# Seams between stages: statistics and sums moved into the next stage, router logits in column groups, early gathers, fewer clears

## The chip, the cores and the metric

One core of one Trainium2 chip runs the whole kernel in one launch. The metric is the device time of that execution in microseconds, lower is better. Engines are called PE (TensorE; PEld is its weight load), DVE (VectorE), ACT (ScalarE), POOL (GpSimd) and SP (SyncE, which only issues DMAs here).

## What is computed

Four layers over a residual stream X of 2048 tokens of 256 channels, float32; the tokens are 4 sequences of 512. Each layer takes the layer norm of X and adds its result to X:

```python
def _layernorm(x, axis=-1, eps=1e-05):
    m = jnp.mean(x, axis=axis, keepdims=True)
    v = jnp.var(x, axis=axis, keepdims=True)
    return (x - m) / jnp.sqrt(v + eps)
```

1. Causal attention, 32 heads of 8 channels, 8 key/value heads, rotary position.
2. Experts "m0": a sigmoid router picks 2 of 8 experts (inner size 640), whose outputs are added with weights; two shared experts serve every token.
3. A recurrent layer (RWKV6): token mixing with the token before, low-rank mixing weights, a data-dependent decay, a state per head, a gate, an output projection.
4. Experts "m1": a softmax router picks 2 of 16 experts (inner size 176), plus shared experts of inner size 352.

```python
def _swiglu(t, wa, wb, wo):
    h = jax.nn.silu(t @ wa.T) * (t @ wb.T)
    return h @ wo.T
```

## The kernel before

X stays in SBUF as 16 tiles of 128 tokens. The program is a sequence of blocks; each engine has its own instruction list in a block, semaphores order them, and all engines meet in a barrier where a block ends.

**Semaphores.** A `Shop` allocates a stage's tiles and semaphores. When the stage ends its `clear` (L65, L66) clears its semaphores and holds a barrier: 15 times in the program. `raise_all` (L69 to L73) adds 1 to each semaphore of a new stage from SP's queue, then holds a barrier.

**Layer norms.** `layer_norm_stats` is a block of its own ahead of each layer: 16 `bn_aggr` on DVE over half statistics that the stage before left (`bn_stats`), then variance plus epsilon, a square root on ACT, a reciprocal on DVE. In the third (ln2), SP loads the recurrent layer's mixing weights and POOL clears a tile (`load_first`, `zero_mixes`).

**Attention** runs 32 groups (a sequence and a key/value head each) in one block. The hand-written list `SLOT` gives the steps of one slot in order, each with a delay in groups: S scores (L522, L524 masks), whose maximum DVE takes (L451), E scores transposed (L538) and exponentiated by ACT (L479), M the transposition of the maxima (L566) that POOL has prepared (L435), L and MR the DMA of them and back, T, C, V, O, N, P the remaining transpositions, causal cuts, values (L554) and normalization. PE's queue is in order.

**Experts, first block** (`moe_shared_and_routing`, "m0s" and "m1s"). DVE normalizes X to xn (L768), SP stores xn to DRAM and loads the shared weights (L732 to L748, shared down at L736), PE transposes xn tile by tile (L939) into one of two banks, ACT copies each out, and PE takes the router logits (L947): per tile two matmuls that have the 128 tokens as rows and the 8 or 16 experts as columns, all in `ybank[0]`. From them DVE picks two experts per token and gives every pair a row in expert order; POOL scatters token numbers to these rows (L761, 32 indirect DMAs) and they are read back as the lists `token` and `row`. The last row of `token` is ready at `row_made` 3. PE, ACT and DVE meanwhile run the shared experts (L966, L975). DVE's routing chain is spread between its shared work.

**Experts, second block** (`moe_routed`, "m0r" and "m1r"; 39 tiles of 128 rows in m0). POOL gathers xn rows for a tile (L1053, four tiles ahead), PE transposes (L1156), up and gate (L1168), transposes h (L1177), down (L1188), POOL scatters y rows to DRAM (L1063). When all scatters have landed SP loads for each of the 16 token tiles the pair of y rows (L1042, eight buffers), DVE adds weight times row to X (L1127, 32 instructions) and, in m0, takes `bn_stats` (L1135). In m1 SP stores X to the output.

**Recurrent layer** (`rwkv`). POOL clears the state tiles (L1388 to L1391). For each of the 4 sequences DVE makes xn (L1467), PE transposes it into `xs`, DVE takes dx (L1473) and the mixed inputs (L1478, L1490); PE runs the low-rank products, ACT moves them out (L1631; Tanh, later Exp for the decay); then a level-wise scan (L1529 DVE, L1433 POOL, L1808 PE) and the output.

The order of the program: ln0, attention, ln1, m0s, m0r, ln2, rwkv, ln3, m1s, m1r. Stages of the profiled execution in us: groups 85 to 404, output projection 405 to 438, ln1 439 to 441, m0s 444 to 682, m0r 684 to 1005 with its sums from 986, ln2 1007 to 1013, rwkv 1016 to 1375, ln3 1376 to 1378, m1s 1381 to 1480, m1r 1482 to 1644.

Of the kernel before, what the change touches and what calls it, by code (L numbers as in the profile page):

```python
# [7 lines left out]
P = 128  # L8
# [31 lines left out]
UP = 1  # L40


class Shop:
# [113 lines left out]
def attention_projections(nc, X, W, consts, ln, heads, values):  # L157
# [10 lines left out]
    with ExitStack() as stack:  # L168
# [135 lines left out]
SLOT = [("E", 0, 0), ("T", 0, 6), ("S", 0, 2), ("E", 1, 0), ("C", 3, -1), ("S", 1, 2), ("E", 2, 0), ("M", 0, 1), ("L", 0, 5), ("L", 1, 4),  # L304
# [367 lines left out]

def moe_shared_and_routing(nc, m, X, W, consts, ln, route, loads):
# [5 lines left out]
    with ExitStack() as stack:  # L679
# [7 lines left out]
        silu = sb("silu", [P, 2, 512])  # L687
        scores = sb("scores", [P, TILES, E])
# [28 lines left out]
        names = ["xn_made", "x_turned", "XT_made", "logits", "tables", "scored", "topped", "chosen", "ranked",  # L717
                 "totals", "prefix", "placed", "row_init", "rows_put", "rows_back", "row_made", "expert_made",
# [37 lines left out]
        def _(pool):  # L756
            pool.wait_ge(s["row_init"], UP + 16)
            pool.wait_ge(s["placed"], UP + PLACED)
            for k in range(2):
                for T in range(TILES):  # L760
                    pool.indirect_dma_start(  # L761
                        out=d["rows"], out_offset=bass.IndirectOffsetOnAxis(position[:, k, T:T + 1], 0),
                        in_=rows[:, k, T:T + 1], in_offset=None).then_inc(s["rows_put"], 16)

        @block.vector
        def _(dve):
            for T in range(TILES):
                dve.tensor_scalar(xn[:, T, :], X[:, T, :], mean_var[:, T, 0:1], rstd[:, T:T + 1],  # L768
                                  ALU.subtract, ALU.mult).then_inc(s["xn_made"], 1)
            logits = ybank[0][:, 0:TILES * E].rearrange("p (t e) -> p t e", e=E)  # L770
            wide = [P, TILES, E]
            if m.softmax:
                dve.wait_ge(s["logits"], UP + TILES)
                dve.tensor_reduce(small[:, 0, :], logits, AX_X, ALU.max).then_inc(s["scored"], 1)
                dve.wait_ge(s["scored"], UP + 1)
                dve.tensor_tensor(rank[:], logits, small[:, 0, :].unsqueeze(2).to_broadcast(wide),
# [9 lines left out]
            else:  # L786


                dve.wait_ge(s["logits"], UP + TILES)
                dve.tensor_scalar(rank[:], logits, -88.0, None, ALU.max).then_inc(s["scored"], 1)  # L790
# [93 lines left out]
            dve.wait_ge(s["x_turned"], UP + TILES)  # L884
# [47 lines left out]
        def _(pe):  # L932
            for T in range(TILES + 1):
                if T < TILES:
                    pe.wait_ge(s["xn_made"], UP + T + 1)
                    if T >= 2:
                        pe.wait_ge(s["XT_made"], UP + T - 1)
                    for c in range(DC):
                        mm = pe.transpose(tbank[T % 2][:, c * P:(c + 1) * P], xn[:, T, c * P:(c + 1) * P],  # L939
                                          ident[:])  # L940
                    mm.then_inc(s["x_turned"], 1)
                if T == 0:
                    pe.wait_ge(W["router_loaded"], 16)
                if T:
                    pe.wait_ge(s["XT_made"], UP + T)
                    for c in range(DC):
# [1169 lines left out]
```

## Time and profile before

| what | value |
|---|---|
| median of three runs | 1646.93 us (1646.79 to 1650.57) |
| the profiled execution | 1645.96 us |
| its span in the trace | 1644.2 us, granted PE clock 0.916 |
| busy | PE 1375.5 us, DVE 746.0, ACT 474.3, POOL 463.4 |

The span runs from the first to the last instruction in the trace; the rest of the execution's time, 1.76 us, lies around it. Positions below are microseconds from the span's start. The granted clock is TensorE's, as a share of 2.4 GHz; 0.50 is its level of 1.2 GHz. A row names the line of the kernel, the engine, the operation, what it writes and reads, and in brackets how long the engine had been idle before and what released it. "PEq", "SPq" and so on are the engines' queues (sequencers).

### The profile page before, as it was taken

How to read it: one execution, taken by the hardware profiler on the slowest of the kernel's cores; microseconds unless marked ns; L12 is line 12 of the kernel's file. 1: busy time of each engine (PE TensorE's matmuls, PEld its weight loads, DVE VectorE, ACT ScalarE, POOL GpSimd, SP SyncE). 2: the span in 40 equal slices, each digit the busy share in tenths (PEclk: the TensorE clock that was granted, in tenths of full speed). 3: DMA queues.
4: the chain of work that ended last, by engine and by line, in shares of the span. 5: the costliest groups of instructions: out<-in, count | busy, mean ns of one | idle time of the engine just before them, and what ended most of it. 6: DMA issues, size and time to landing. Idle time of an engine off the chain costs nothing. (4 is left out here: it accounts for less than half of the span.)

```text
span 1644.2 us, 22832 instructions
## 1 busy us (share of the span) xinstructions
PE 1375.5 (84%) x7040; PEld 872.2 (53%) x7041; DVE 746.0 (45%) x1763; ACT 474.3 (29%) x1011; POOL 463.4 (28%) x609
## 2 busy tenths in 40 slices
PE   4499999998599999699999980978787865888993
PEld 2255555554466645466666650455555564455662
DVE  6767777773531111022222225285858563522224
ACT  2346666665120111021122111303030301103331
POOL 0023333332006000122222211233333321345772
PEclk9769999998879999899999995999999975899996
DMA  2122222220191000201111115200000003302235
GB/s 102 25 57 65 54 59 54 52 46 3 42 407 43 1 0 0 67 26 38 38 35 35 38 39 184 97 1 1 1 0 1 1 1 99 71 1 77 96 96 185
DMA packets 48269, 92.07 MB, mean 56 GB/s; under 512 B 12700, under 2 KB 25180, under 8 KB 46044
## 3 DMA queue, kind: packets, MB, share of 16 engines
q1 hardware_dynamic: 37884, 68.46, 13.3%
q0 software_dynamic: 10304, 22.59, 4.5%
q8 instruction: 43, 0.70, 0.2%
q14 instruction: 38, 0.31, 0.1%
HBM read 69.05 MB, written 21.97 MB: 55 GB/s over the span
## 5 line engine op out<-in xcount | busy, mean ns | idle before, releaser
L451 DVE TENSOR_REDUCE attn_neg<-attn_bank_s 128x1 f32<-128x384 f32 (+3 forms) x352 | 208.1, 637 | 92.7 <-PE attn_bank_s L524 83.9
L479 ACT ACTIVATE attn_PT<-attn_bank_e 128x512 f32<-128x512 f32 (+1 forms) x352 | 180.6, 564 | 99.4 <-PE attn_bank_e L538 89.0
L1168 PE MATMUL m0r_gu<-m0w_up,m0r_xgT 128*128 x468 | 176.5, 527 | 0.0
L522 PE MATMUL attn_bank_s<-attn_KT,attn_QT 72*128 72x384 bf16 (+3 forms) x512 | 143.6, 315 | 5.7 <-DMA attn_KT<-attn_q 5.7
L966 PE MATMUL m0s_gu<-m0s_XT,m_w_shared_gu 128*128 (+1 forms) x320 | 140.8, 601 | 0.0
L538 PE MATMUL attn_bank_e<-attn_QT,attn_KT 75*128 75x256 bf16 (+3 forms) x512 | 128.4, 305 | 0.7 <-ACT attn_PT L479 0.3
L1168 PEld LDWEIGHTS m0r_gu<-m0w_up,m0r_xgT 128*128 128x128 f32 x468 | 86.9, 192 | 78.2 <-issue 76.2
L419 POOL TENSOR_SCALAR_AFFINE_SELECT attn_PT<-attn_PT 128x512 f32<-128x512 f32 x128 | 81.5, 637 | 157.7 <-ACT attn_PT L479 157.7
L1118 DVE TENSOR_TENSOR m0r_h<-m0r_silu,m0r_gu 128x640 f32<-128x640 f32 x39 | 32.0, 821 | 186.3 <-ACT m0r_silu L1092 186.3
L524 PE MATMUL attn_bank_s<-maskq,identb 128*128 128x128 bf16 x512 | 104.0, 228 | 0.0
L966 PEld LDWEIGHTS m0s_gu<-m0s_XT,m_w_shared_gu 128*128 128x128 f32 x320 | 61.6, 193 | 76.0 <-issue 75.8
L1063 POOL DMA_INDIRECT m_y<-m0r_y,m_row x39 | 38.4, 984 | 208.4 <-ACT m0r_y L1100 208.4
L1808 PE MATMUL rwkv_bank<-rwkv_R,rwkv_K 128*128 128x128 f32 x448 | 71.2, 314 | 28.3 <-DVE rwkv_K L1529 28.2
L554 PE MATMUL attn_bank_o<-attn_PT,attn_values 128*32 128x512 f32 (+3 forms) x1024 | 90.6, 448 | 0.9 <-ACT attn_PT L479 0.7
L1808 PEld LDWEIGHTS rwkv_bank<-rwkv_R,rwkv_K 128*128 128x128 f32 x448 | 63.4, 219 | 37.5 <-issue 37.2
L1053 POOL DMA_INDIRECT m0r_xg<-m_xn,m_token x39 | 37.6, 964 | 159.3 <-POOLq L73 146.8
L1433 POOL TENSOR_TENSOR rwkv_R<-rwkv_R,rwkv_tot 64x256 f32<-64x256 f32 x56 | 47.2, 848 | 111.9 <-PE rwkv_bank L1808 111.1
L522 PEld LDWEIGHTS attn_bank_s<-attn_KT,attn_QT 72*128 72x128 bf16 x512 | 51.5, 101 | 46.4 <-DVE attn_neg L451 34.3
L975 PE MATMUL m0s_ybank<-m_w_shared_d,m0s_work 128*128 128x256 f32 x320 | 70.1, 380 | 6.0 <-DVE m0s_work L877 6.0
L929 ACT ACTIVATE m0s_silu<-m0s_gu 128x512 f32<-128x512 f32 x40 | 23.9, 597 | 172.3 <-PE m0s_gu L966 172.3
L877 DVE TENSOR_TENSOR m0s_work<-m0s_silu,m0s_gu 128x512 f32<-128x512 f32 x40 | 27.5, 687 | 100.4 <-ACT m0s_silu L929 100.4
L1092 ACT ACTIVATE m0r_silu<-m0r_gu 128x640 f32<-128x640 f32 x39 | 27.5, 704 | 155.0 <-PE m0r_gu L1168 155.0
(282 smaller groups left out, 2440.1 us busy)
## 6 DMA issues: line engine op xcount, KB each, us to landing
m0w_up<-m_up SPq DMA_DIRECT2D x8, 1280.0 KB, 17.1
attn_QT<-attn_q SPq DMA_DIRECT2D x48, 192.0 KB
m1w_up<-m_up SPq DMA_DIRECT2D x4, 1408.0 KB, 13.1
m0r_pair<-m_y SPq DMA_DIRECT2D x16, 256.0 KB, 3.6
m1r_pair<-m_y SPq DMA_DIRECT2D x16, 256.0 KB, 4.1
attn_q<-attn_SQ SPq DMA_DIRECT2D x16, 240.0 KB, 2.4
m_w_down_early<-m_down SPq DMA_DIRECT2D x4, 768.0 KB, 26.5
m_w_down_early<-m_down SPq DMA_DIRECT2D x4, 704.0 KB
```

The costliest lines, as they stand in the source:

```text
L419: pool.affine_select(diagonal, diagonal, [[0, REP], [1, P]], ALU.is_ge, zero, base=0, channel_multiplier=-1).then_inc(s["p_masked"], 1)
L451: dve.tensor_reduce(neg[:, g % 2].rearrange("p (a i) -> p a i", i=ST)[:, a0:a1, i], by_head(bank_s[at % BANKS_S], a1 - a0, (i + 1) * P), A ...
L479: act.activation(PT[:, (ST * g + j) % PTS, a0 * width:a1 * width], bank_e[at % BANKS_E][:, 0:(a1 - a0) * width], ACT.Exp, scale=SCALE).the ...
L522: pe.matmul(bank[:, at0:at0 + width], QT[0:STACK, m % RING, a, half, i * P:(i + 1) * P], KT[0:STACK, m % RING, half, 0:width], start=True, ...
L524: mm = pe.matmul(bank[:, at0 + width - P:at0 + width], identb[:], maskq[:], start=False, stop=True)
L538: mm = pe.matmul(bank[:, at0:at0 + width], KT[:, m % RING, half, j * P:(j + 1) * P], QT[:, m % RING, a, half, j * P:S], start=True, stop=True)
L554: mm = pe.matmul(bank_o[32 * a:32 * a + 32, n * P:S], values[:, g, n, :], PT[:, (ST * g + n) % PTS, a * width:(a + 1) * width], start=n == ...
L966: mm = pe.matmul(gu[0:n, 2 * (c % 2) + half, :], wgu[:, dc, col:col + n], rhs, start=dc == 0, stop=dc == DC - 1)
L975: mm = pe.matmul(ybank[t % 2][:, 0:D], hT[0:n, c, t * P:(t + 1) * P], wd[0:n, c, :], start=c == 0, stop=c == NS - 1)
L1168: mm = pe.matmul(gu[:, i, 0:n], xgT[:, u % 2, c * P:(c + 1) * P], W["up"][:, bass.ds(e, 1), c, col:col + n].rearrange("p a n -> p (a n)"), ...
L1433: pool.tensor_tensor(v, v, block_totals(tot, bottom, 64, q, n, 0, h), ALU.mult).then_inc(s["rr_made"], 1)
L1808: mm = pe.matmul(bank[:, t * P:(t + 1) * P], K[:, q, t * P:(t + 1) * P], right, start=True, stop=True)
```

## The change

- `clear` only notes the semaphores; they are cleared, with a barrier, once more than 64 have gathered (that is at the end of m0s, at the end of rwkv) and at the program's end.
- `raise_all` spreads its increments over the five engines.
- ln1, ln2 and ln3 are no blocks any more. m0s and m1s begin with the aggregations, square root and reciprocal; rwkv does them batch by batch.
- In `SLOT` the entry ("S", 2, 2) moves ahead of ("M", 0, 1), both L entries and ("MR", 0, 1). It is PE's order that changes.
- xn is transposed by pairs of tiles into a full bank (8 copies by ACT). The router's weights are padded to 32 columns; the logits are eight matmuls with 32 output rows, 512 tokens wide, sequence b in rows 32b of `ybank[0]`, then one ACT copy and four transposes to `ybank[1]`.
- POOL issues the first four gathers of the routed block at the end of the first block's list, after `row_made` 3.
- m0's last sums go to rwkv: SP loads the pairs of sequence 0, the mixing weights, then the pairs of sequences 1 to 3, then the rest. DVE does `combine(0)` first, `combine(1)` before dx of sequence 0, `combine(2)` after its mixed inputs, `combine(3)` after the second mix; a second square root on ACT stands after sequence 0's Tanh.
- m1's last sums: for tiles 2, 5, 8, 11 and 13 ACT scales the pair in place and POOL adds it to X; DVE keeps the other 11.

```diff
@@ Shop, raise_all
     def clear(self):
-        self.nc.clear_and_free_semaphores(self.sems)
-        self.nc.all_engine_barrier()
+        RETIRED.extend(self.sems)
+        if len(RETIRED) > 64:
+            self.nc.clear_and_free_semaphores(RETIRED)
+            self.nc.all_engine_barrier()
+            RETIRED.clear()
 def raise_all(nc, sems):
-    for sem in sems:
-        nc.sync.sem_inc(sem, UP)
+    engines = (nc.sync, nc.gpsimd, nc.scalar, nc.vector, nc.tensor)
+    for i, sem in enumerate(sems):
+        engines[i % len(engines)].sem_inc(sem, UP)
     nc.all_engine_barrier()
@@ SLOT
-SLOT = [("E", 0, 0), ("T", 0, 6), ("S", 0, 2), ("E", 1, 0), ("C", 3, -1), ("S", 1, 2), ("E", 2, 0), ("M", 0, 1), ("L", 0, 5), ("L", 1, 4),
-        ("MR", 0, 1), ("S", 2, 2), ("E", 3, 0), ("C", 0, 0), ("S", 3, 2), ("E", 4, 0), ("V", 2, -1), ("V", 3, -1), ("O", 0, -1),
+SLOT = [("E", 0, 0), ("T", 0, 6), ("S", 0, 2), ("E", 1, 0), ("C", 3, -1), ("S", 1, 2), ("E", 2, 0), ("S", 2, 2), ("M", 0, 1), ("L", 0, 5), ("L", 1, 4),
+        ("MR", 0, 1), ("E", 3, 0), ("C", 0, 0), ("S", 3, 2), ("E", 4, 0), ("V", 2, -1), ("V", 3, -1), ("O", 0, -1),
@@ new
+def pair_of(y, T):
+    return y[2 * T * P:2 * (T + 1) * P, :].rearrange("(p k) n -> p (k n)", k=2)
+def gather(pool, route, d, j):
+    pool.indirect_dma_start(out=route["xg"][:, j % AHEAD, :], out_offset=None, in_=d["xn"],
+                            in_offset=bass.IndirectOffsetOnAxis(route["token"][:, j:j + 1], 0)
+                            ).then_inc(route["gathered"][j % AHEAD], 16)
@@ moe_shared_and_routing
+            pool.wait_ge(s["row_made"], UP + 3)
+            for j in range(AHEAD):
+                gather(pool, route, d, j)
...
             for T in range(TILES):
+                dve.bn_aggr(mean_var[:, T, :], ln["halves"][:, T, :]).then_inc(s["aggr_made"], 1)
...
-            for T in range(TILES):
-                act.wait_ge(s["x_turned"], UP + T + 1)
-                act.activation(XT[:, :, T * P:(T + 1) * P],
-                               tbank[T % 2][:, 0:D].rearrange("p (c n) -> p c n", c=DC),
+            act.wait_ge(s["veps_made"], UP + 1)
+            act.activation(root[:], veps[:], ACT.Sqrt).then_inc(s["root_made"], 1)
+            for i in range(TILES // 2):
+                act.wait_ge(s["x_turned"], UP + i + 1)
+                act.activation(XT[:, :, 2 * i * P:2 * (i + 1) * P], tbank[i % 2][:].rearrange("p (c n) -> p c n", c=DC),
                                ACT.Copy).then_inc(s["XT_made"], 1)
+            act.wait_ge(s["by_expert"], UP + 1)
+            act.activation(lT[:], ybank[0][:], ACT.Copy).then_inc(s["lT_made"], 1)
...
-                    for c in range(DC):
-                        mm = pe.matmul(ybank[0][:, (T - 1) * E:T * E], XT[:, c, (T - 1) * P:T * P],
-                                       W["router"][:, c, :], start=c == 0, stop=c == DC - 1)
...
+            for c in range(DC):
+                for b in range(B):
+                    mm = pe.matmul(ybank[0][32 * b:32 * b + 32, :], W["router"][:, c, :], XT[:, c, b * S:(b + 1) * S],
+                                   start=c == 0, stop=c == DC - 1, skip_group_check=True)
+            mm.then_inc(s["by_expert"], 1)
+            pe.wait_ge(s["lT_made"], UP + 1)
+            for t in range(ST):
+                mm = pe.transpose(ybank[1][:, t * P:(t + 1) * P], lT[:, t * P:(t + 1) * P], ident[:])
@@ moe_routed
+            if out_view is not None:
+                for i, T in enumerate(BY_POOL):
+                    for k in range(2):
+                        pool.wait_ge(s["scaled"], UP + 2 * i + k + 1)
...
+                        pool.tensor_tensor(X[:, T, :], pair[:, T % PAIRS, k * D:(k + 1) * D], X[:, T, :],
+                                           ALU.add).then_inc(s["summed_pool"], 1)
+            if out_view is not None:
+                for T in BY_POOL:
+                    loaded(act, T)
+                    for k in range(2):
+                        rows_k = pair[:, T % PAIRS, k * D:(k + 1) * D]
+                        act.activation(rows_k, rows_k, ACT.Copy, scale=route["weight"][:, T, k:k + 1]
+                                       ).then_inc(s["scaled"], 1)
@@ rwkv
+            pairs_of(0)
+            W["load_first"](sp)
+            for b in range(1, B):
+                pairs_of(b)
+            W["load_rest"](sp)
...
+            def combine(b):
+                tiles = range(ST * b, ST * (b + 1))
+                dve.wait_ge(paired[b], 16 * ST)
+                for k in range(2):
+                    for t, T in enumerate(tiles):
...
+                        dve.scalar_tensor_tensor(X[:, T, :], pair[T][:, k * D:(k + 1) * D], W["weight"][:, T, k:k + 1],
+                                                 X[:, T, :], ALU.mult, ALU.add).then_inc(summed, 1)
+                for t, T in enumerate(tiles):
...
+                    dve.bn_stats(in_halves[:, T, :], X[:, T, :]).then_inc(in_halved, 1)
+                for T in tiles:
...
+                    dve.bn_aggr(mean_var[:, T, :], in_halves[:, T, :]).then_inc(aggr_made, 1)
...
+                if b == 0:
+                    combine(1)
                 for t in range(ST):
                     read(dve, b, ("xT", t))
...
+                    if b == 0 and i == 1:
+                        combine(3)
+                        variances(1, B)
...
                 move(("dw1",), tw[:], S, ACT.Tanh, rows=slice(0, D_DECAY))
+                if b == 0:
+                    act.wait_ge(veps_made, 2)
+                    act.activation(root[:, ST:TILES], veps[:, ST:TILES], ACT.Sqrt).then_inc(root_made, 1)
```

## Rows read from the trace of the kernel before

**Rows 1.** Head of the page: busy time of each engine.

```profile
PE 1375.5 (84%) x7040; PEld 872.2 (53%) x7041; DVE 746.0 (45%) x1763; ACT 474.3 (29%) x1011; POOL 463.4 (28%) x609
```

**Rows 2.** Stretches: length, busy PE, PEld, DVE, ACT, POOL, PE clock, DMA share, GB/s.

```profile
981.00:1022.00 41.00, 0.00 (x0) 0.00 (x0) 20.16 (x68) 1.50 (x2) 7.51 (x7) 0.54 0.51 155
1390.00:1401.00 11.00, 11.00 (x58) 11.00 (x58) 0.00 (x0) 3.88 (x11) 0.00 (x0) 0.50 0.76 243
```

**Rows 3.** Groups by line, 437 to 445: count, ns min/mean/max, first to last start.

```profile
L65 POOLq DRAIN  x2: 58/64/71, 438.9 to 441.8; - x2
L66 SPq EVENT_SEMAPHORE  x2: 17/17/17, 439.3 to 442.1; - x2
L72 SPq EVENT_SEMAPHORE  x21: 17/17/17, 442.2 to 443.4; - x21
```

**Rows 4.** Waits of 100 to 380 (us, count, longest), then the timeline of one group.

```profile
PEld attn_bank_x L566 <- POOL attn_nm L435: 16.8, 29, 0.8
...
244.36 0.24 PE L566 MATMUL attn_bank_x<-identb,attn_nm 128*48 128x128 bf16 x1 [0.22 <-POOL attn_nm L435]
244.53 0.28 PE L522 MATMUL attn_bank_s<-attn_KT,attn_QT 72*128 72x256 bf16 x1
244.88 0.38 PE L538 MATMUL attn_bank_e<-attn_QT,attn_KT 75*128 75x512 bf16 x1
```

**Rows 5.** Timeline of the first expert layer's front; last, a DMA's time to landing.

```profile
443.73 5.26 DVE L768 TENSOR_SCALAR m0s_work<-X,mean_var,rstd 128x256 f32<-128x256 f32 x16 [2.41 <-PEq L73]
448.35 0.44 SPq L736 DMA_DIRECT2D m_w_shared_d<-m_shared_d  x1
463.92 9.72 PE L966 MATMUL m0s_gu<-m0s_XT,m_w_shared_gu 128*128 128x512 f32 x16
...
m_w_shared_d<-m_shared_d SPq DMA_DIRECT2D x1, 1280.0 KB, 12.7
```

**Rows 6.** Timeline of the second expert layer's front.

```profile
1381.17 5.25 DVE L768 TENSOR_SCALAR m1s_work<-X,mean_var,rstd 128x256 f32<-128x256 f32 x16 [3.12 <-PEq L73]
1401.79 0.42 DVE L774 TENSOR_REDUCE m1s_small<-m1s_ybank 128x16 f32<-128x256 f32 x1 [15.37 <-PE m1s_ybank L947]
```

**Rows 7.** Timeline of attention, value matmuls of 32 columns each.

```profile
248.08 1.06 PE L554 MATMUL attn_bank_o<-attn_PT,attn_values 128*32 128x512 f32 x8
```

**Rows 8.** Indirect DMAs and queue drains by line; then timeline and chain in m0r and m1r.

```profile
L761 POOL DMA_INDIRECT m_rows<-m0s_rows,m0s_position x32: 955/959/1142, 497.5 to 536.9; - x32
L679 POOLq DRAIN  x2: 17822/17825/17828, 522.7 to 1446.1; - x2
L1000 POOLq DRAIN  x2: 7627/8280/8932, 980.3 to 1619.3; - x2
...
980.58 0.96 POOL L1063 DMA_INDIRECT m_y<-m0r_y,m_row  x1 [3.01 <-ACT m0r_y L1100]
...
692.89 6.94 PE L1168 MATMUL m0r_gu<-m0w_up,m0r_xgT 128*128 x12
...
1487.81 2.23 PE m1r_gu L1168 x4
```

**Rows 9.** A DMA's time to landing, then the timeline of the recurrent stage's front.

```profile
m0r_pair<-m_y SPq DMA_DIRECT2D x16, 256.0 KB, 3.6
...
1015.74 3.55 POOL L1388 MEMSET rwkv_R<- 128x2048 f32 x2 [7.62 <-POOLq L73]
1021.59 1.38 DVE L1467 TENSOR_SCALAR rwkv_xn<-X,mean_var,rstd 128x256 f32<-128x256 f32 x4 [12.68 <-POOL rwkv_xs L1391]
1024.60 1.22 DVE L1473 TENSOR_TENSOR rwkv_dx<-rwkv_xs 128x1024 f32<-128x1024 f32 x1 [1.63 <-ACT rwkv_xs L1641]
1042.66 0.69 ACT L1631 ACTIVATE rwkv_xx<-rwkv_bank,rww_decay 128x512 f32<-128x512 f32 x1 [2.38 <-PE rwkv_bank L1706]
```

**Rows 10.** The chain's row of the last sums; POOL's adds in the scan by line.

```profile
1628.17 10.82 DVE X L1127 x27
...
L1433 POOL TENSOR_TENSOR rwkv_R<-rwkv_R,rwkv_tot x56: 614/842/1362, 1068.5 to 1334.6; 64x256 f32<-64x256 f32 x56
```

More of the change, by code:

```diff
@@ L40 @@
 UP = 1
+RETIRED = []
 class Shop:
@@ L1010, in moe_routed @@
         y = sb("y", [P, AHEAD, D])
-        pair = sb("pair", [P, PAIRS, 2 * D])
+        pair = sb("pair", [P, PAIRS, 2 * D]) if out_view is not None else None
         gu = ps("gu", [P, 3, 512])
@@ L1026, in moe_routed, with loaded @@
         block = stack.enter_context(nc.Block())
+        def loaded(eng, T):
+            eng.wait_ge(paired[T % PAIRS], 16 * (T // PAIRS + 1))
         def summed(eng, T):
-            eng.wait_ge(s["summed"], UP + min(2 * T + 3, 2 * TILES))
+            done = sum(t <= T for t in by_dve)
+            eng.wait_ge(s["summed"], UP + min(2 * done + 1, 2 * len(by_dve)))
+            by_pool = sum(t <= T for t in BY_POOL)
+            if by_pool:
+                eng.wait_ge(s["summed_pool"], UP + min(2 * by_pool + 1, 2 * len(BY_POOL)))
+        by_dve = [T for T in range(TILES) if T not in BY_POOL]
         @block.sync
@@ L1051, in _ @@
         def _(pool):
-            def gather(j):
-                pool.indirect_dma_start(out=xg[:, j % AHEAD, :], out_offset=None, in_=d["xn"],
-                                        in_offset=bass.IndirectOffsetOnAxis(route["token"][:, j:j + 1], 0)
-                                        ).then_inc(gathered[j % AHEAD], 16)
-            for j in range(AHEAD):
-                gather(j)
             for j in range(NT):
@@ L1215, in moe @@
         shop = Shop(nc, stack, m.tag + "_")
-        route = {"weight": shop.sb("weight", [P, TILES, 2]), "expert": shop.sb("expert", [P, m.NT], I32),
+        route = {"weight": W["weight"], "expert": shop.sb("expert", [P, m.NT], I32),
                  "row": shop.sb("row", [P, m.NT], I32), "token": shop.sb("token", [P, m.NT], I32)}
+        route["xg"] = shop.sb("xg", [P, AHEAD, D])
+        route["gathered"] = [shop.sem(f"gathered{i}") for i in range(AHEAD)]
         W["down_early"] = shop.sb("w_down_early", [m.rows, m.E, m.early, D])
@@ L1979, in program @@
                 attention(nc, X, W, consts, ln)
+        weights = [sb(f"m{i}_weight", [P, TILES, 2]) for i in range(2)]
         with ExitStack() as moe0_stack:
@@ L1983, in program @@
             W0 = {"up": up0, "up_loaded": sem("m0_up_loaded"), "up_loads": MOE0.E, "dram": dram["m0"],
-                  "down_src": d["m0_down"], "up_src": d["m0_up"]}
+                  "down_src": d["m0_down"], "up_src": d["m0_up"], "weight": weights[0]}
             if 1 in run:
-                layer_norm_stats(nc, X, "ln1", ln, ln["halves"] if 0 in run else None)
                 moe(nc, MOE0, X, W0, consts, ln)
@@ L1992, in program @@
             W1 = {"up": up1, "up_loaded": sem("m1_up_loaded"), "up_loads": 4, "dram": dram["m1"],
-                  "down_src": d["m1_down"]}
+                  "down_src": d["m1_down"], "weight": weights[1]}
             with ExitStack() as rw:
@@ L2037, in program @@
                     Wr["load_rest"] = load_rest
-                    layer_norm_stats(nc, X, "ln2", ln, ln["halves"] if 1 in run else None, meanwhile={"sync": load_first, "gpsimd": zero_mixes})
+                    Wr.update(load_first=load_first, zero_mixes=zero_mixes, weight=weights[0], y=dram["m0"]["y"])
                     rwkv(nc, X, Wr, consts, ln)
@@ L2043, in program @@
             if 3 in run:
-                layer_norm_stats(nc, X, "ln3", ln, ln["halves"] if 2 in run else None)
                 moe(nc, MOE1, X, W1, consts, ln, out_view)
```

164 lines of the change are left out of this document (105 added, 59 removed).

## Prediction

> **What bounds the kernel now.** I read the page first: its head line [rows 1] shows TensorE (PE) busy 84% of the span and no other engine above 45%. The chain of waits names PE almost everywhere, so the change can pay in two ways only: at the seams between stages, where PE does nothing, and where PE's own queue stands still inside a stage. The stretch tables show two such seams [rows 2]: from 981 to 1022 us PE has no instruction at all in 41 us while VectorE (DVE) is busy 20.16; in front of the second expert layer PE is busy all the time but at a granted clock of 0.50, its level of 1.2 GHz, on transposes and router matmuls. The small groups around one barrier [rows 3] give the price of clears and of semaphore raises, and attention's waits [rows 4] where PE's queue stands. The sum below is made against the profiled execution's own 1645.96 us (span 1644.2 and 1.76 around it); the median of the runs, 1646.93, lies 0.97 higher. A measurement of this kernel can tell about 0.3%, 5 us, from no change.
>
> **Clears, raises, blocks.** POOL's queue leaves the stage at 438.9, the clear is released at 439.3 [rows 3]: 0.4 for a clear and its barrier. The 21 raises take 1.2 us on SP's queue, 0.06 each; over five engines a fifth of it. In front of the groups this is worth three clears and 0.6 of raises: **-1.8**.
>
> **Attention's order.** In 29 groups PE's weight queue waits 16.8 us for POOL's L435 at L566 [rows 4], 0.58 each; the array itself stood 0.22 ahead of that matmul. The change puts score step 2 (244.53 to the next step at 244.88, 0.35) ahead of that wait. Its bank has been read by DVE earlier, so it can run there. If the array's idle time counts, a group gains 0.22; if the queue's, up to the whole 0.35, and I take 0.33 as the queue wait is longer than the step: 31 groups give **-10** (bounds 0, if what follows waits instead, and -13 with the final groups' waits).
>
> **Front of the first expert layer.** Two barriers, the norm's own block and a clear go: the block that made xn from 443.73 [rows 5] starts 4.1 us earlier, near 439.5, and SP's loads with it. The shared down weights were issued at 448.35 and took 12.7, so they land at 461.05 - 4.1 = 457.0. The router is done before that: in the slow case below it takes 15.9 us from the new start, 455.4. The first shared matmul then starts at 457.0 and not at 463.92: **-7.0** (6.8 to 7.8, as the store of xn or the weights are last).
>
> **Front of the second expert layer.** This front has no clear left but the recurrent stage's own; SP starts 4.4 earlier, and xn starts at 1378.75 and not 1381.17 [rows 6]. PE did 58 instructions in 11.00 us at clock 0.50 [rows 2], half 128-column transposes, half 16-column matmuls, 0.38 the pair, of which I give 0.30 to the transpose. After: 32 transposes 9.6, last copy 0.4, the router, a copy 0.6, four transposes 1.2. The router's eight 512-wide matmuls of 32 output rows are of the kind that attention ran eight of in 1.06 us at full clock [rows 7], 2.1 at half. Sum with xn's first tile: 1378.75 + 0.3 + 9.6 + 0.4 + 2.1 + 0.6 + 1.2 = 1392.9 against 1401.79: -8.9. If the clock rises during this stretch it is about 1389.6: -12.2. The stretch before never rose above 0.50; without the small matmuls PE is loaded more densely. I take **-9.5**, nearer to the measured clock.
> The Trainium skill ("TensorE: Matmul & The Clock Gate", section "Part 4: PE-mode transpose") says that full clock doesn't engage in transpose mode. By it this term would be -8.9 and the total 0.6 more; the trace agrees so far, as the stretch of transposes stayed at 0.50.
>
> **Early gathers.** POOL now issues four gathers at the end of the routing block, ahead of the block's exit. An indirect DMA costs POOL 0.96, and 32 of them took 39.4 us, 1.27 apart [rows 8]. Before, the exit of the first layer's block was at 682 and not held by POOL, the gathers ran in the next, and PE's first expert matmul came at 692.89. POOL's queue drain is what is new: behind the row scatters it lasted 17.8 us from 522.7 on and ended at 540.5, 2.7 after the last of them (536.9 + 0.95); it had cover from the shared experts, and at the new place that cover is gone. Gathers 682.4 to 687.2, drain to 689.9, clear and raises 1.0, ScalarE's table load and the first transposes 2.1: 693.05 against 692.9, **+0.4** with rounding of the start. In the second layer the gathers landed quickly and the first matmul chain ran at 1487.81, first matmul 1487.4; now the last gather ends at 1486.05, drain to 1488.7, raises 0.7, table and transposes 2.0: 1491.4, **+4.0**. Behind the expert layers' own y scatters the drain lasted 7.6 and 8.9 us [rows 8], ending 6.4 and 7.7 after the last scatter (980.3 + 7.6 = 987.9 against 981.5 in m0), with pair loads running. I take 2.7, since here too nothing else moves; 6.4 to 7.7 is the upper bound, +4 and +5 more.
>
> **Into the recurrent stage.** Before: sums, norm block, loads, then memsets 1015.74, xn 1021.59, dx 1024.60 [rows 9]. After: the last y scatter leaves POOL at 981.5 [rows 8] and the expert block ends with POOL's drain, 981.5 + 2.7 = 984.2; raises of 33 semaphores over five engines and a barrier, 1.1: 985.3. SP issues four pair loads of about 0.44 [rows 5] to 987.1, landing 3.6 later [rows 9], 990.7. DVE's 20.16 us in that stretch [rows 2] were the sums and statistics of four batches and little more: 4.9 a batch. Batch 0 to 995.6, deviation with ScalarE's square root 1.0, xn at 996.6 to 998.0. The twelve mixing loads and four more pair loads are issued to 994.1 and land by some 999.2; batch 1's sums end at 1004.1 and dx follows: 20.4 earlier. Batches 2 and 3 lie beside the mixing matmuls, but the second square root stands between Tanh and the Exp of 1042.66 [rows 9]: batch 3's sums come late for it and two table loads of ScalarE stand around it, so that Exp and the matmuls behind it lose about 2.9: **-17.5** (-15 to -20). POOL's memsets, twice 3.55 [rows 9], now run to 992.5 beside batch 0's sums. If DVE could not run beside them it would start at 992.5 and not at 990.7, 1.8 of the lower bound.
> The Trainium skill ("SBUF — State Buffer", section "Who interferes with whom") says that a DVE instruction with two SBUF inputs contends with a GpSimd one that reads SBUF, not with one that only writes it. By it the memsets cost nothing; no row before shows that pair.
>
> **Last sums.** DVE's 27 grouped sums took 10.82, 0.40 each [rows 10]. 22 on DVE are 8.8 and ten adds on POOL 5.8 by the nearest row, POOL's adds of 0.61 alone and 0.84 beside DVE. If the two lock each other out the sums take 14.5 and not 12.7, +1.8; if they don't, -2. The last stores end behind them, final clears -0.5: **-0.2** (-2.5 to +1.5).
>
> **The sum.** -1.8 - 10 - 7.0 - 9.5 + 0.4 + 4.0 - 17.5 - 0.2 = -41.6; 1645.96 - 41.6 = **1604.4 us**.
>
> **Rivals.** *Long drains.* Behind gathers and behind the last scatter POOL's drain takes the 6.4 to 7.7 of the expert layers [rows 8]: +4 and +5 at the gathers, +3.8 at the recurrent stage's start, with 3 more where the table loads fall behind it: 1620. For it: both drains of that length were behind indirect DMAs with full rows. Against: other loads ran then. Chance 0.2.
> *Attention gives nothing*: PE is in order, and what comes after M (its DMA, L, MR) is late by the 0.35 that was gained: 1614.4. For it: the next step is one that DVE and ScalarE feed. Chance 0.2.
> *Full clock in the routing stretches*: 1601.7; it shares the likeliest one's range, 0.1.
> *Slower than before*: step 2 waits for DVE's read of its bank, as the order of DVE hasn't changed, and M, the m store, MR and E3 of every group stand behind it on PE's queue. It decides from 41.6/32 = 1.3 us a group, and is over 0.3% slower from 1.45. Against: the bank was free over a microsecond before. Chance 0.03.
> That the change does not do what it says is ruled out for the seams, as their blocks are gone from the program.
>
> **How the numbers follow.** Likeliest case, all terms as taken: 0.47, own range 1598 to 1610. Full clock 0.1, long drains 0.2, no gain in attention 0.2, slower 0.03. Range 1592 (attention -13, the clock term, recurrent -20, last sums -2) to 1626 (long drains and half of attention's gain lost). Faster by over 0.3%: all but the last, and 0.01 in between: 0.96, 0.01, 0.03.
>
> **What would show it.** L566's wait for POOL falls from 16.8 us to 6.7 (29 times 0.58 - 0.35); the first shared matmul is near 445 (463.9 less 1.8, 10 and 7.0); the 41 us without PE become some 16 (981 to the first xn at 996.6, all of it moved by the terms ahead of it); POOL's drain in the routing stages ends about 2.7 after the last gather; from dx to the Exp 2.9 more than before; 1381 to 1402 becomes 14 us. Wrong it would be made by a drain of several microseconds, by a score step that waits in attention, or by DVE's sums in the recurrent stage lying ahead of its mixing work and not beside it.

## The result

The changed kernel takes 1620.29 us (four runs, 1618.43 to 1621.88) against 1646.89 before (1646.79 to 1650.57): ratio 0.9833, 95% interval 0.9815 to 0.9851. The forecast of 1604.4 was 16 us too fast. The profiled execution took 1619.50 us where it had taken 1645.96, 26.5 less; its span fell from 1644.2 to 1617.8.

The head line of its page answers to [rows 1]: PE's share is the same 84%, its busy time 19 us less.

```profile
PE 1356.6 (84%) x6952; PEld 848.3 (52%) x6953; DVE 745.6 (46%) x1755; ACT 480.0 (30%) x1010; POOL 471.6 (29%) x619
```

Lay the same event of both traces side by side and the 26.5 us fall into the terms of the sum. Each line is the further shift between two events; up to rounding, the shifts add up to the change of the span.

| stretch | predicted | measured |
|---|---|---|
| start to the first score matmul | -1.8 | -2.1 |
| groups of attention | -10 | -4.7 |
| output projection, a clear | with the first | -1.8 |
| front of the first expert layer, to its last add | -7.0 | -7.6 |
| its gathers, to the end of the expert tiles | +0.4 | +0.4 |
| into the recurrent stage, to its end | -17.5 | -11.0 |
| front of the second expert layer | -9.5 | -10.7 |
| its gathers, to the first expert matmul | +4.0 | +4.4 |
| its expert tiles | 0 | +2.4 |
| last sums, stores and clears | -0.2 | +4.2 |
| sum | -41.6 | -26.5 |

Two lines hold two things each. Of the output projection's -1.8, 0.7 are the clear in front of it and 1.1 are eight matmuls in which PE's clock rose sooner (2.52 us where they had taken 3.61). The gathers' +0.4 of the first layer is +1.2 up to the first expert matmul, where the forecast's term ended, and -0.8 in the tiles behind it.

**Seams.** The timeline of the changed kernel where the recurrent stage begins (start, length, engine, line, what it writes and reads, idle time before and releaser) answers to [rows 9]:

```profile
964.86 0.96 POOL L1113 DMA_INDIRECT m_y<-m0r_y,m_row  x1 [3.01 <-ACT m0r_y L1159]
973.43 1.17 POOL L2153 MEMSET rww_w<- 128x1280 f32 x1 [7.62 <-POOLq L80]
974.66 3.55 POOL L1467 MEMSET rwkv_R<- 128x2048 f32 x2
978.86 3.25 DVE L1544 SCALAR_TENSOR_TENSOR X<-rwkv_tot,m_weight,X 128x256 f32<-128x256 f32 x8 [17.26 <-DMA rwkv_tot<-m_y]
984.40 1.38 DVE L1580 TENSOR_SCALAR rwkv_xn<-X,mean_var,rstd 128x256 f32<-128x256 f32 x4
987.48 3.25 DVE L1544 SCALAR_TENSOR_TENSOR X<-rwkv_z,m_weight,X 128x256 f32<-128x256 f32 x8 [1.70 <-DMA rwkv_z<-m_y]
992.27 1.22 DVE L1588 TENSOR_TENSOR rwkv_dx<-rwkv_xs 128x1024 f32<-128x1024 f32 x1
```

The last scatter ends at 965.8 and nothing of the next stage moves until 973.4: 7.6 us where I had put 3.8. The idle time of 7.62 ahead of POOL's memset points at POOL's queue. Its drains, by line, answer to [rows 8]: durations in ns (least, median, longest), then the starts of the first and the last.

```profile
L698 POOLq DRAIN  x2: 8236/8266/8297, 665.5 to 1443.0; - x2
...
L1047 POOLq DRAIN  x2: 7301/7349/7397, 964.6 to 1608.9; - x2
L1047 SPq DRAIN  x2: 7/7/7, 967.6 to 1613.4; - x2
```

A drain's record starts while the instructions ahead of it still run, so read its end: 964.6 + 7.3 = 971.9, 6.1 after the last scatter; in the two routing blocks 673.7 and 1451.3, 3.3 after the last gather. In the last block SP had its stores at 1613.4 and POOL's drain ended at 1616.3. There it began behind POOL's last add, 19 us after the last scatter, and took 7.4 all the same.

**Batch 3.** Around its sums the timeline and the stretches (length, busy PE, PEld, DVE, ACT, POOL, granted clock of PE, DMA share, GB/s) of the changed kernel show:

```profile
1005.47 1.79 DVE L1544 SCALAR_TENSOR_TENSOR X<-rwkv_y,m_weight,X 128x256 f32<-128x256 f32 x2
...
1011.35 1.41 DVE L1607 SCALAR_TENSOR_TENSOR rwkv_tmp<-rwkv_bank,rww_maa,rwkv_dx 128x512 f32<-128x512 f32 x2
1011.47 0.21 ACT L1777 ACTIVATE rwkv_root<-rwkv_veps 128x12 f32<-128x12 f32 x1 [2.86 <-DVE rwkv_veps L1556]
1011.70 1.28 ACT L1754 ACT_TABLE_LOAD   x1
...
1013.00 1.27 ACT L1754 ACTIVATE rwkv_xx<-rwkv_bank,rww_decay 128x512 f32<-128x512 f32 x2
1013.83 6.36 PE L1832 MATMUL rwkv_bank<-rwkv_xf,rww_k 128*128 128x512 f32 x8 [3.32 <-ACT rwkv_xx L1754]
```

```profile
1006.00:1010.50 4.50, 4.50 (x10) 1.34 (x8) 4.50 (x11) 1.87 (x2) 0.98 (x1) 1.00 0.92 391
1010.50:1013.80 3.30, 0.01 (x1) 0.00 (x1) 2.22 (x9) 2.30 (x4) 1.55 (x2) 0.79 0.11 44
1013.80:1016.00 2.20, 2.17 (x3) 1.17 (x4) 0.00 (x0) 1.50 (x3) 0.58 (x1) 0.50 0.00 0
```

PE stands 3.3 us, and its row names what released it: the Exp on ACT (1013.00). The Exp stands behind the second square root, which had waited 2.86 us for batch 3's statistics, and behind one more table load of 1.28. This is the path that the prediction had described. DVE's third mix (1011.35) is held by the same sums, but the matmuls that read it, those of r, come at 1021.7. The key matmuls behind the gap run at 0.50: the same eight took 3.67 us before and take 6.36 now. In the seven other profiles that keep this gap they take 5.1 to 6.6.

**Attention.** The wait at the maxima's transposition fell as forecast, from 16.8 us in 29 groups [rows 4] to 5.0:

```profile
PEld attn_bank_x L573 <- POOL attn_nm L442: 5.0, 27, 0.3
```

and the period of a group, read at that matmul, from 9.45 (244.36 to 253.81) to 9.16:

```profile
241.85 0.24 PE L573 MATMUL attn_bank_x<-identb,attn_nm 128*48 128x128 bf16 x1
...
251.01 0.24 PE L573 MATMUL attn_bank_x<-identb,attn_nm 128*48 128x128 bf16 x1
```

**Fronts of the expert layers.** The first shared matmul waits for the shared weights, as forecast, 448.16 where 445 was forecast (the 3 us are attention's), against 463.92 in [rows 5]:

```profile
448.16 1.22 PE L1010 MATMUL m0s_gu<-m0s_XT,m_w_shared_gu 128*128 128x512 f32 x1 [3.66 <-DMA m_w_shared_d<-m_shared_d]
```

In the second layer the timeline of PE shows 32 transposes, then the router at 1360.79; the stretches show the granted clock rising to 1.00 while PE does nothing but transposes. In [rows 2] it stayed at 0.50.

```profile
1353.59 4.27 PE L980 MATMUL m1s_tbank<-ident,m1s_work 128*128 128x128 f32 x20 [7.12 <-DVE m1s_work L800]
...
1360.79 1.92 PE L987 MATMUL m1s_ybank<-m1s_XT,m_w_router 128*32 128x512 f32 x16 [0.78 <-ACT m1s_XT L953]
1363.42 0.66 PE L992 MATMUL m1s_ybank<-ident,m1s_silu 128*128 128x128 f32 x4 [0.71 <-ACT m1s_silu L956]
```

```profile
1356.00:1358.00 2.00, 1.86 (x11) 1.25 (x9) 2.00 (x8) 1.43 (x4) 0.00 (x0) 0.71 0.82 184
1358.00:1360.00 2.00, 1.83 (x12) 1.26 (x12) 0.38 (x2) 1.62 (x3) 0.00 (x0) 1.00 1.07 356
```

**Expert tiles of the second layer.** The first matmul is 4.4 later in relation to the last add, and the tiles behind it are slow, because PE's clock rises later: in the stretch from 1458 it is still 0.50, where before it had reached 1.00 four us after the first matmul.

```profile
1454.00:1458.00 4.00, 3.17 (x7) 1.66 (x8) 0.34 (x1) 0.70 (x2) 0.29 (x1) 0.50 0.15 33
1458.00:1462.00 4.00, 4.00 (x11) 2.81 (x11) 0.76 (x2) 0.70 (x2) 0.00 (x0) 0.50 0.02 4
```

PE had stood 10.4 us ahead of them, and 6.4 in the kernel before, but the length of that gap doesn't decide how soon the clock rises; two of the experiments below show it. With drains at slack places PE stood 9.2 us, was granted 1.00 five us after the first transpose, and the tiles took 131.4 us (134.3 in the changed kernel, 131.9 before). With four mends it stood only 5.6 us, was still at 0.57 in the same stretch, and they took 134.1. The stretch from 5 to 9 us behind the first transpose, first with the drains, then with the four mends:

```profile
1452.66:1456.66 4.00, 3.58 (x18) 2.54 (x19) 1.52 (x4) 1.32 (x4) 0.19 (x1) 1.00 0.01 4
...
1434.26:1438.26 4.00, 3.99 (x12) 2.88 (x12) 0.60 (x2) 0.70 (x2) 0.00 (x0) 0.57 0.03 8
```

So these 2.4 us are the clock's rise, which comes sooner or later; what decides when stays open.

### The profile page after: what moved, and what is told of

It is laid out like the page before. It is cut to its first block and busy times, and to the rows that moved or that the text cites. A ratio compares the mean times of both kernels' runs of the same rounds, so it can differ in the third digit from the quotient of the medians.

```text
span 1617.8 us, 22496 instructions
## 1 busy us (share of the span) xinstructions
PE 1356.6 (84%) x6952; PEld 848.3 (52%) x6953; DVE 745.6 (46%) x1755; ACT 480.0 (30%) x1010; POOL 471.6 (29%) x619
## 5 line engine op out<-in xcount | busy, mean ns | idle before, releaser
L687 POOL DMA_INDIRECT m_xg<-m_xn,m_token x86 | 82.8, 963 | 200.7 <-DVE m_token L942 164.0
L1492 POOL TENSOR_TENSOR rwkv_xf<-rwkv_tmp,rwkv_xs 128x512 f32<-128x512 f32 x40 | 48.2, 1223 | 89.4 <-DVE rwkv_tmp L1607 77.8
```

The source lines that it names most:

```text
L687: pool.indirect_dma_start(out=route["xg"][:, j % AHEAD, :], out_offset=None, in_=d["xn"], in_offset=bass.IndirectOffsetOnAxis(route["token ...
```

## The experiments

All are edits of the changed kernel, timed in five rounds beside the kernel before. Medians of the changed kernel itself differ by 1.7 us and its executions by 11, so differences of a few us between two experiments are read from stretches of their profiles.

### The changed kernel again

> The changed kernel itself, once more, as the base of the other three. Both theories expect its earlier median, 1620.3 us, within 1.5 us.

Measured: 1621.97 us (1614.90 to 1626.11), ratio 0.9845 (0.9819 to 0.9871). The median is as expected, the spread is not: 11 us. The profile says where it lies. The second interval of the groups (from 99.75 to 109.94 here) is 10.2 us, in the first profile of the changed kernel it was 13.1 (99.83 to 112.95), and in the kernel before 11.0. The work is the same and the granted clock is not:

```profile
102.00:106.00 4.00, 4.00 (x22) 1.37 (x21) 1.83 (x4) 1.61 (x4) 0.63 (x1) 0.64 0.65 149
106.00:110.00 4.00, 4.00 (x44) 2.43 (x41) 3.21 (x6) 3.15 (x7) 1.63 (x6) 1.00 0.02 4
```

against, in the first profile of the changed kernel,

```profile
102.00:106.00 4.00, 4.00 (x18) 1.14 (x17) 1.56 (x3) 1.47 (x3) 0.66 (x2) 0.50 0.68 159
106.00:110.00 4.00, 4.00 (x23) 1.72 (x22) 2.08 (x3) 1.19 (x2) 0.64 (x1) 0.50 0.02 4
```

So 3 us of attention's missing gain are a rise of the clock that comes some microseconds sooner or later. Over all the groups this profile shows 7.3 us less than before, the first 4.7.

### Gathers back in the routed block

```diff
-            pool.wait_ge(s["row_made"], UP + 3)
-            for j in range(AHEAD):
-                gather(pool, route, d, j)
@@ moe_routed
+            for j in range(AHEAD):
+                gather(pool, route, d, j)
             for j in range(NT):
```

> The four early gathers go back to the start of the routed block. Theory (the drain of POOL at the routing block's exit costs more than the early issue gains, and in the second layer the longer idle of PE also keeps the granted clock low in the first expert tiles): the stretch from the last add of the routing block to the first expert matmul gets 1.3 us shorter in the first expert layer and 4.4 in the second, and the first expert tiles of the second layer, now 2.4 us slower than before, are quick again: 8 us less, 1612. Rival (the drain is free of the gathers, it is the clears and raises that moved): no change, 1620.

Measured: 1613.92 us, ratio 0.9802 (0.9781 to 0.9823), 8.1 less than the changed kernel on the same chip. From the last add to the first expert matmul it takes 11.3 us in the first layer (12.9 with early gathers) and 6.7 in the second (11.9), and the second layer's tiles are quick again (128.1 us to the last up matmul, 130.7 with early gathers). Issuing early loses, as the theory said: 1.6 and 5.2 us at the two seams, of which the first layer's tiles give 1 back. That the longer idle also slows the second layer's tiles is not shown: the clock rose early here, but with four mends, over the same short gap, it rose late.

### Drains at places where nobody waits

```diff
+            pool.drain()
             pool.wait_ge(s["row_made"], UP + 3)
             for j in range(AHEAD):
@@ moe_routed, behind the y scatter of tile j
+                if out_view is None and j == NT - 7:
+                    pool.drain()
@@ ahead of the last sums' adds
+                pool.drain()
                 for i, T in enumerate(BY_POOL):
```

> POOL gets three drains of its own at places where nobody waits for it: after the 32 row scatters of a routing block, seven tiles ahead of the end of the first layer's routed block, and after the last y scatter of the second. Theory (a drain of POOL takes about 0.082 us for every indirect DMA since the last drain, whether or not they have landed: 32 took 2.7, 78 took 6.4, 94 took 7.7): the drains at the exits shrink to 0.4 us in both routing blocks (from 3.3), to under 1 us at the end of the first routed block (from 6.1) and to 0 at the end (from 7.4): 2.9 + 2.9 + 5.3 + 2.9 = 14 us less, 1606, and some 2 us more where PE's shorter idle lets its clock rise earlier. Rival (a drain waits for the last transfers to land, a fixed time that depends on the traffic): the drains at the exits stay as they are, 1620.

Measured: 1609.14 us, ratio 0.9765 (0.9740 to 0.9790), 12.8 less than the changed kernel. The drains that are left at the exits, by line:

```profile
L698 POOLq DRAIN  x2: 6938/7006/7075, 668.2 to 1439.5; - x2
L1048 POOLq DRAIN  x2: 53/1531/3009, 966.9 to 1601.0; - x2
```

In the last block it is 0.05 us instead of 7.4: what the drain had to do was done by the one ahead of the adds. At the end of the first routed block it ends 1.8 us behind the last scatter instead of 6.1, and in the first routing block (675.1) 2.0 behind the last gather instead of 3.3. The rival falls: the drains at the exits did shrink, though the same transfers run ahead of them. The theory's law is right in part: 32, 78 and 94 indirect DMAs since the last drain cost 2.7, 6.4 and 7.7, 0.082 each (36 cost 3.3, a little above that), whether they carry one number a row (the 32) or 256 channels, and even long after they have landed (the last block's 7.4). The run with the gathers back bears it out, as it has four more since the last drain in both routed blocks: 6.5 where it was 6.1 with 74, 7.7 where it was 7.4 with 90. But below that lies a floor of 1.8 to 2.1 us, with 8 or 4 of them, that I had put at 0.4 to 1. It fits that the last transfer has to land; no run tells that apart from another fixed cost. So the four drains gave 1.3, 1.2, 4.1 and 2.8 us, 9.4 and not 14. That the time still fell by 12.8 is luck in part: the clock rose earlier in the second layer's tiles (2.9 us), and the key matmuls took 5.1 us and not 6.4.

### Batch 3 one mix later

```diff
-                    if b == 0 and i == 1:
+                    if b == 0 and i == 2:
                         combine(3)
@@ the second square root: from behind Tanh to behind the copies of r
```

> The sums of batch 3 stand one mix later in the recurrent stage (after the third mix of sequence 0 and not the second), the second square root after the copies of r. Theory (the sums held the third mix by 2.7 us, PE stood 3.3 us, and its granted clock fell to half, which made the key matmuls another 2.7 longer): the stretch from dx to the first pair product of the scan is 5.4 us shorter, 1615; PE's clock stays at 1.00 through the key matmuls. Rival A (only the wait, no clock effect): 2.7 shorter, 1617.6. Rival B (table loads of ScalarE around the square root are what delays): they only move, 1620.

Measured: 1614.28 us, ratio 0.9798 (0.9773 to 0.9824), 7.7 less. From dx to the first product of r, u and k it takes 29.3 us instead of 35.5, 6.2 less. Stretches of this kernel, from the third mix on, and the key matmuls from its timeline:

```profile
1005.00:1009.20 4.20, 4.19 (x10) 1.43 (x10) 3.14 (x4) 1.65 (x3) 2.32 (x2) 1.00 0.92 389
1009.20:1012.80 3.60, 3.60 (x10) 1.69 (x9) 3.60 (x11) 2.24 (x5) 0.00 (x0) 1.00 0.08 34
```

```profile
1008.69 3.67 PE L1832 MATMUL rwkv_bank<-rwkv_xf,rww_k 128*128 128x512 f32 x8
```

PE has no gap, its clock stays at 1.00 and the eight matmuls take 3.67. Rival A falls: half of the loss was the wait, the other half the clock behind it. Rival B's forecast, no gain, falls too, but not its mechanism. The edit moved the sums and the square root together, and in the changed kernel's timeline the Exp waits behind both: 2.86 us of waiting for the statistics, then the square root and a table load of 1.28. The theory's path, the third mix, was not the one that held PE. Moving the square root alone would part the two; no run did it.

### Attention's order of before

```diff
-... ("E", 2, 0), ("S", 2, 2), ("M", 0, 1), ("L", 0, 5), ("L", 1, 4), ("MR", 0, 1), ("E", 3, 0), ...
+... ("E", 2, 0), ("M", 0, 1), ("L", 0, 5), ("L", 1, 4), ("MR", 0, 1), ("S", 2, 2), ("E", 3, 0), ...
```

> Attention's order of before in the changed kernel. Theory (step 2 fills a wait of PE's queue; the period of a group went from 9.45 to 9.16 us): the period is 9.45 again, 0.29 x 29 = 8.4 us more, 1629. Rival (the 4.7 us that attention's groups lost in the one profile are all that the order is worth, the rest comes back in waits at the start of the groups): 1625.

Measured: 1626.65 us (1624.08 to 1629.57), ratio 0.9870 (0.9850 to 0.9891): 4.7 to 6.4 more than the changed kernel's two medians, between the two theories. In the profile the period is 9.45 in every settled group, and the groups take 7.4 us longer than in the changed kernel's first profile, 10.1 longer than in its second. The order is worth its 0.29 a group; the clock at the start of attention blurs the whole by 3. Over all profiles here, eight of the nine with the new order need 309.8 to 315.0 us for the groups (the ninth, at a low clock, 324.4), the two with the old one 318.3 and 321.1.

### Last sums by DVE alone

```diff
-BY_POOL = (2, 5, 8, 11, 13)
+BY_POOL = ()
```

> The last sums by DVE alone, as before. Theory (sharing with POOL makes the sums end 1.9 us later relative to the last scatter, and POOL's drain of 7.4 us, which lay beside the sums before, now begins only behind POOL's last add and ends 2.9 after the last store): 4.8 less, 1615.5, and the end follows SP's wait for the store and not POOL's drain. Rival (the sharing itself pays, the tail is bound by the pair loads): sums end later or at the same time, only the drain's 2.9 come back, 1617.4.

Measured: 1613.98 us (1611.87 to 1615.37), ratio 0.9796 (0.9778 to 0.9815), 6 to 8 less. From the last scatter to the end of the sums it takes 17.9 us with DVE alone, 20.4 (19.9 in the second profile) with POOL's share. And POOL's drain is back under the sums: it begins at 1585.3 and is over, 8.4 us later, while DVE has 10 us to go; SP's queue ends last. From the last scatter to the end of the span the profile is 4.5 us shorter, near the forecast's 4.8; the rest of the 6 to 8 lies elsewhere, within the spread of the medians.

```profile
L1047 POOLq DRAIN  x2: 7299/7873/8447, 961.5 to 1585.3; - x2
...
L1047 SPq DRAIN  x2: 7/7/7, 964.4 to 1608.4; - x2
```

### The router as before, whole and in part

Transposes and logits tile by tile, as in the kernel before:

> Transposes tile by tile and the router's logits tile by tile, as before, in both expert layers. Theory: 9.6 us more in the second expert layer's front; in the first the shared down weights' landing hides part, the first shared matmul comes 20.2 us after xn's start and not 15.1, 5.1 more: together 14.7, 1635. Rival A (the first layer is bound by the shared weights either way): 9.6, 1630. Rival B (the clock, 1.00 in the changed fronts, is what paid, and it comes back with denser transposes whatever the router's form): under 5 us more.

Measured: 1634.32 us, ratio 0.9928 (0.9907 to 0.9948), 12 to 14 more. In the profile 9.0 of it lie in the second front and 4.7 in the first, which waits for the logits and no longer for the weights. The clock is 0.50 in the second front, of which this is the later part:

```profile
1365.00:1376.00 11.00, 11.00 (x58) 11.00 (x57) 0.00 (x0) 4.31 (x10) 0.00 (x0) 0.50 0.71 211
```

Then the transposes by pairs kept, and only the column groups undone:

```diff
-                    mm = pe.matmul(ybank[0][32 * b:32 * b + 32, :], W["router"][:, c, :], XT[:, c, b * S:(b + 1) * S],
+            for T in range(TILES):
+                for c in range(DC):
+                    mm = pe.matmul(ybank[0][:, T * E:(T + 1) * E], XT[:, c, T * P:(T + 1) * P],
+                                   W["router"][:, c, 0:E], start=c == 0, stop=c == DC - 1)
```

> Transposes by pairs of tiles as in the changed kernel, but behind them the router as 32 matmuls of 8 or 16 columns, one tile after the other, in place of the column groups, the copy and the four transposes. Theory A (what paid is the clock: transposes that stand alone bring PE to 1.00, mixed with narrow matmuls they stayed at 0.50 for 20 us): the transposes reach 1.00 as in the changed kernel, and the 32 narrow matmuls take about 0.15 each at that clock, 4.8 us for the 4.8 that column groups, copy and transposes took (1359.3 to 1364.1): logits within 1 us of the changed kernel, time 1620. Theory B (the router in column groups itself pays): the narrow matmuls pull the clock back to 0.50 or take 0.3 each, 5 us more in the second expert layer and, behind the shared weights, 1 to 2 more in the first: 1626.

Measured: 1631.30 us (1627.43 to 1643.68), ratio 0.9901 (0.9878 to 0.9925), 9 to 11 more. The profiled execution is its slowest, with 10 us of it in attention at a low clock; the fronts are not touched by that. The logits come 7.6 us later after xn in the second layer and the first shared matmul 3.3 later in the first. Stretches of the second layer's front, and the row of its router matmuls:

```profile
1373.00:1376.20 3.20, 2.87 (x19) 1.82 (x17) 1.54 (x5) 2.55 (x5) 0.00 (x0) 0.93 0.93 299
1377.00:1380.00 3.00, 3.00 (x28) 3.00 (x28) 0.00 (x0) 1.15 (x1) 0.00 (x0) 1.00 1.09 382
1380.00:1383.00 3.00, 3.00 (x18) 3.00 (x17) 0.00 (x0) 0.00 (x0) 0.00 (x0) 0.55 0.71 249
1383.00:1387.60 4.60, 4.60 (x23) 4.60 (x23) 0.00 (x0) 0.00 (x0) 0.00 (x0) 0.50 0.48 114
```

```profile
1376.99 10.81 PE L985 MATMUL m1s_ybank<-m_w_router,m1s_XT 128*128 128x16 f32 x64 [0.78 <-ACT m1s_XT L953]
```

The transposes bring the clock to 1.00; in 64 narrow matmul passes, with both PE and its weight load recorded as busy throughout, it is back at 0.50 within some 4 us, in the first layer as in the second. Theory B holds, and more strongly than its 5 us. The narrow passes took 0.107 us each while the clock was 1.00 (28 in 3.00 us); at that rate all 64 would need 6.9 us, an estimate, and they took 10.8. So some 4 us of the 7.6 are the clock that falls in them, and column groups took that away too, not only the instructions.

### Four mends

Gathers at the start of the routed block; `combine(1)` behind the mixed inputs, `combine(2)` behind the third mix, `combine(3)` behind the product of r, u and k with the square root behind the gates; the drain at tile NT - 7 of the first routed block; last sums by DVE alone.

```diff
                 if b == 0:
-                    combine(1)
...
                 if b == 0:
-                    combine(2)
+                    combine(1)
...
-                    if b == 0 and i == 1:
-                        combine(3)
-                        variances(1, B)
+                    if b == 0 and i == 2:
+                        combine(2)
...
+                if b == 0:
+                    combine(3)
+                    variances(1, B)
```

> The changed kernel with four mends: gathers at the start of the routed block; sums of batch 1 behind the mixed inputs of sequence 0, of batch 2 behind the third mix, of batch 3 behind the product of r, u and k, the second square root behind the gates; POOL's drain seven tiles ahead of the end of the first routed block; last sums by DVE alone. Theory: 8 (measured for the gathers) + 6 (measured for batch 3) + 4.9 (dx no longer waits for batch 1) + 4.3 (measured for the first routed block's drain) + 4.8 (tail) = 28 less, 1593. Rival (the mends' savings overlap in the clock at the seams): 22 less, 1599. A miss in batch 1 or 2 would show as DVE's sums between the mixes with PE idle over 3 us and its clock at 0.50.

Measured: 1592.90 us (1590.93 to 1594.73), ratio 0.9669 (0.9650 to 0.9688) to the kernel before, 27 to 29 less than the changed kernel. The sum of the priced savings, 28, is met, and the rival's 22 is not. By stretch, against the changed kernel's first profile: 8.9 to dx (drain and batch 1), 7.3 in the rest of the recurrent stage, 5.0 in the tail, and 6.1 for the gathers instead of 8, as the clock rose late in the second layer's tiles; another 1.4 lie in attention and what surrounds it, which no mend touched. In its timeline batch 1's sums lie beside the first mixing matmuls and hold nobody:

```profile
982.53 1.42 DVE L1592 SCALAR_TENSOR_TENSOR rwkv_xx<-rwkv_dx,rww_maa_x,rwkv_xs 128x512 f32<-128x512 f32 x2
983.86 3.25 DVE L1545 SCALAR_TENSOR_TENSOR X<-rwkv_z,m_weight,X 128x256 f32<-128x256 f32 x8
984.04 5.33 PE L1833 MATMUL rwkv_bank<-rwkv_xx,rww_w 128*128 128x512 f32 x8 [3.33 <-issue]
```

## Why the prediction was right and wrong

**Right in sign, and in the steps that follow a timeline.** Clears and raises ahead of attention (-2.1 for -1.8), the front of the first expert layer (bound by the landing of the shared down weights), the cost of the gathers in both layers, and the way from batch 0's landing to xn (5.5 us for 5.9) came within 1 us of their terms. The clear ahead of the output projection (0.7) was not priced, nor the clock that rose sooner there (1.1). The second front was -10.7 for -9.5, between the two sums I had made for the clock staying low (-8.9) and rising (-12.2); the term had been set by the low clock, and the clock rose, part of the way. That it came out near is a hedge between two sums, not a forecast of the rise.

**Attention, -10 for -4.7.** The mechanism was right and the size nearly so: 0.29 a group where 0.33 was taken, the wait 5.0 for 6.7. Over 29 groups that is 8.4. The other 3 to 4 us are mostly the clock's rise in the second interval, which differs by 3 us between executions of one kernel; a comparison of two single profiles can't resolve this term.

**Into the recurrent stage, -17.5 for -11.0.** Two terms were mis-sized. "The expert block ends with POOL's drain, 981.5 + 2.7": the drain took 6.1, as the drain of the kernel before had behind the same scatters (6.4, [rows 8]). I had both numbers and took the one of the quiet block, reading traffic as the cause; the number of indirect DMAs was. And "Exp and the matmuls behind it lose about 2.9" named the right path but priced the wait alone (3.3); the clock behind the gap added 2.7. A misreading had no effect: "twice 3.55" for POOL's memsets takes a row for one of two that it holds together (1.8 each), but with the other memsets of that block they fill 7.0 us all the same.

**Second layer's tiles, 0 for +2.4.** I ended the term at the first matmul. PE stands at 0.50 behind the seam, and how soon its clock rises there differs from profile to profile by about 3 us; the prediction had no term for it, and the length of the seam doesn't give one.

**Last sums, -0.2 for +4.2.** The cover was not checked: before, POOL's drain lay under DVE's sums. Work given to POOL moved the drain behind them, 2.9 us, and the sums themselves ended 1.9 later, the upper bound I had given for DVE and POOL together.

**Rivals.** "Long drains" gave 1620 and the time is 1620, but only its part at the recurrent stage came true; at the gathers the drain was 3.3 and not 6.4 to 7.7. The agreement of its number is chance: the rest came from the clock and the tail.

**The two rules drawn on.** Batch 0's eight sums begin at 978.86 beside POOL's memsets, which run to 980.5, and each takes 0.479 to 0.485 us, inside the memsets' time and behind it; the eight take 3.25 together, as batch 1's do with POOL idle. On this the Trainium skill ("SBUF — State Buffer", section "Who interferes with whom") and the trace agree. In 1358 to 1360 PE did only transposes and was granted 1.00: here the rule of the Trainium skill ("TensorE: Matmul & The Clock Gate", section "Part 4: PE-mode transpose") doesn't hold for these float32 transposes, and the measurement decides.

## What to carry to other kernels

Price a POOL drain at a block's exit by the indirect DMAs since the last one, and put one of your own where POOL has slack, before giving POOL late work or late gathers. Where PE runs at full clock, price a gap of some 3 us twice: its length, and what the work behind it takes at half clock. Behind a seam where PE is at half clock anyway, leave a margin of 3 us for the rise and don't read it from two single profiles. Sums moved into another stage should go where DVE's idle time is longer than they are, and not merely beside other work; look too at which engine waits for their result, here ACT's square root with the Exp behind it.

## What the runs showed of the hardware

- POOL's drain: 2.7, 6.4 and 7.7 us with 32, 78 and 94 indirect DMAs since the last drain, 7.4 with 90 of them 19 us after the last one, 0.05 with none, and 1.8 to 2.1 with 8 or 4 fresh ones. In four profiles with the same drains its length was the same to 0.1 us.
- PE's clock: after 3.3 us without work it was 0.50 where it had been 1.00. It fell to 0.50 in 16-column matmuls behind full weight loads too, with PE recorded as busy all the time, and it rose to 1.00 in a stretch of 128-column transposes alone. Behind the seam of the second layer it was 1.00 from 4 to 5 us after the first transpose in three profiles and from 9 to 11 us after it in the other eight. PE had stood 5.6, 6.4 and 9.2 us in the three, 5.6 in one of the eight and some 10.4 in the rest.
- Executions of the changed kernel spread over 11 us. Their profiles differ by 3 us in one interval at the start of attention, where the clock rises at different times.
